# Per-tile norms in two attention layers, and the last stage's second token tile folded into the first convolution, of an eight-core decoder kernel

**Profiler page.** The page is one execution under the profiler, slowest core; times in us unless marked ns, Lnnn a source line. Parts: engine busy times, 40 slices in busy tenths (PEclk is TensorE's granted clock), DMA queues, the critical chain, the costliest instruction groups (busy, mean ns, idle before and its releaser), DMA issues.

```text
span 220.0 us, 9410 instructions; the slowest of 8 cores (219.3 to 220.0 us)
## 1 busy us (share of the span) xinstructions
PE 209.3 (95%) x4011; PEld 153.5 (70%) x4011; DVE 151.9 (69%) x440; ACT 134.4 (61%) x281; POOL 109.7 (50%) x143
## 2 busy tenths in 40 slices
PE   8999989999999999999989999999999999989994
PEld 5766757776777777777767667678677677766542
DVE  5456868876877776964977954785778339974754
ACT  3677778876878876857644644366467426582332
POOL 7468798897788798666468210200650024300200
PEclk9999999999999999999999999999999999999998
DMA  5911113222133223113112000000000000000000
GB/s 127 305 74 42 41 45 81 61 69 68 60 88 91 55 84 93 47 47 91 36 33 61 6 3 0 3 4 0 6 0 3 3 0 3 0 0 3 0 3 24
DMA packets 5657, 9.68 MB, mean 44 GB/s; under 512 B 624, under 2 KB 5104, under 8 KB 5616
## 3 DMA queue, kind: packets, MB, share of 16 engines
q1 hardware_dynamic: 5616, 9.08, 14.9%
HBM read 8.95 MB, written 0.13 MB: 41 GB/s over the span
## 4 chain that ended last, share of the span: by engine, by line
PE 80%; DVE 10%; ACT 5%; issue 3%; POOL 0%; ACTq 0%; DVEq 0%; POOLq 0%
PE psO L1817 13%; PE psS L1749 8%; PE psK L335 7%; PE psT L1766 6%; PE psK L344 6%; PE psV L335 5%; PE psO L344 5%; PE psT L1759 4%; PE psS L335 3%; PE psK L1699 2%; PE psT L335 2%; PE psS L617 2%; PE psQ L335 2%; DVE maxes L1534 2%; PE psQ L1865 2%
## 5 line engine op out<-in xcount | busy, mean ns | idle before, releaser
L1534 DVE TENSOR_REDUCE maxes<-psS 128x16 f32<-128x1024 f32 x31 | 37.8, 1219 | 16.5 <-PE psS L1749 14.9
L1749 PE MATMUL psS<-kx,qT 32*64 32x256 f32 x496 | 34.5, 385 | 0.1
L1766 PE MATMUL psT<-qx,kT 32*64 32x256 f32 x512 | 34.1, 376 | 0.1
L2070 POOL TENSOR_TENSOR qx<-qT,w_A 128x1024 f32<-128x1024 f32 x16 | 30.5, 1906 | 2.8 <-DVE maxes L1546 1.9
L2050 POOL TENSOR_TENSOR kx<-kT,w_A 128x1024 f32<-128x1024 f32 x14 | 26.5, 1893 | 8.4 <-ACT kT L1953 8.4
L1963 ACT ACTIVATE shifted<-psT 128x1024 f32<-128x1024 f32 x16 | 16.4, 1024 | 11.8 <-PE psT L1766 11.8
L1963 ACT ACTIVATE probs<-psT 128x1024 f32<-128x1024 f32 x16 | 16.4, 1023 | 11.4 <-PE psT L1766 11.4
L1817 PEld LDWEIGHTS psO<-vbd,shifted 128*64 128x64 f32 x512 | 16.3, 138 | 5.6 <-issue 5.6
L344 PE MATMUL psK<-ones 128*128 128x256 bf16 x148 | 18.7, 273 | 1.3 <-DVE tempered L763 0.8
L1817 PEld LDWEIGHTS psO<-vbd,probs 128*64 128x64 f32 x512 | 16.3, 138 | 5.1 <-issue 5.0
L1521 POOL TENSOR_TENSOR routerstd<-routevar,minus_half 128x2 f32<-128x2 f32 x7 | 5.0, 721 | 28.5 <-DVE routevar L1498 16.2
(11 more groups left out here) (402 smaller groups left out, 468.5 us busy)
## 6 DMA issues: line engine op xcount, KB each, us to landing
w_D<-weights_D SPq DMA_DIRECT2D x9, 237.0 KB, 2.7
w_F<-weights_F SPq DMA_DIRECT2D x6, 219.5 KB, 2.6
context<-ctx_T SPq DMA_DIRECT2D x2, 512.0 KB, 8.3
w_C<-weights_C SPq DMA_DIRECT2D x4, 209.5 KB, 2.7
x<-x_tiles SPq DMA_DIRECT2D x1, 640.0 KB, 6.7
w_E<-weights_E SPq DMA_DIRECT2D x3, 159.5 KB, 2.3
w_D<-weights_D SPq DMA_DIRECT2D x2, 237.5 KB, 2.9
w_C<-weights_C SPq DMA_DIRECT2D x2, 209.0 KB, 2.6
```

What stands on the lines that cost most here:

```text
L1534: nc.vector.tensor_reduce(maxes[:, k % 2, 2 * half:2 * half + 2, 0:2 * HG], scores[:, :].rearrange("p (g r m) -> p g r m", g=2, m=S), AX.X ...
L1749: last = nc.tensor.matmul(banks[g % 2][o:o + 64, n * 256:n * 256 + 256], qT4[rows_of(g), k % 4, batch(b)], kx2[rows_of(g), k % 2, :, batch ...
L1766: last = nc.tensor.matmul(psT[g % 2][64 * e:64 * e + 64, n * 256:n * 256 + 256], kT4[rows_of(g), k % 4, batch(2 * e + n)], qx2[rows_of(g), ...
L2070: nc.gpsimd.tensor_tensor(qx2[:, k % 2, :, :], bc(qT4[:, k % 4, :], 1, HG), bc(w("headmask"), 2, TOK), ALU.mult).then_inc(t.qx.sem, 1)
```

**Starting point.**

| | us |
|---|---|
| time, median of 3 runs | 221.92 (221.91 to 222.66) |
| profiled execution | 221.86 |
| its span on the slowest core (core 5) | 220.0 |
| spans of the 8 cores | 219.3 to 220.0 |
| busy: PE / DVE / ACT / POOL | 209.3 / 151.9 / 134.4 / 109.7 |

**Reference program.**

```python
def _layernorm(x, axis=-1, eps=1e-05):
    m = jnp.mean(x, axis=axis, keepdims=True)
    v = jnp.var(x, axis=axis, keepdims=True)
    return (x - m) / jnp.sqrt(v + eps)

def act_quant(x):
    scale = 127.0 / jnp.clip(jnp.max(jnp.abs(x), axis=-1, keepdims=True), 1e-05)
    return jnp.clip(jnp.round(x * scale), -128, 127) / scale

def _L1_ffn_ref(x, w1, conv_w, conv_b, w2):          # act_quant of tokens and hidden, ternary weights
    h = bit_linear(x, w1)                            # 128 -> 512
    h = depthwise_conv1d(h.transpose(0, 2, 1), conv_w, conv_b)   # 3 taps over the 64 tokens
    h = jax.nn.silu(h.transpose(0, 2, 1))
    return bit_linear(h, w2)                         # 512 -> 128
...
x = x + L0_attn(_layernorm(x))
x = x + L0_xattn(_layernorm(x), ctx_1024)
x = x + L0_ffn(_layernorm(x))       # experts
x = x + L1_attn(_layernorm(x))      # causal layer, 16 heads with 128-wide queries and keys
x = x + L1_xattn(_layernorm(x), ctx_1024)   # tempered layer: a temperature per head from score statistics
x = x + L1_ffn(_layernorm(x))       # convolved stage, the last
```

**Change tried.** In the causal and the tempered layer variance, power, norm, transpose and copy are done by token tile, with a signal for each: VectorE has one small `vareps` instruction for each tile, GpSimd one power for each. The transpose of the second tile goes to bank `psV` instead of `psK` (causal) or `psQ` (tempered). In the last stage the transpose of token tile 1 is issued within part 0 of the convolution, after the second tap, and the three dummy matmuls behind it are gone; ScalarE makes all three shifted copies of tile 1 before the Silu of tile 0; and the rounding (scale, add 1.5 * 2^23) of tile 1's second half is done by ScalarE, in its order before the copies of the transposed hidden values, while VectorE rounds and clips the first half.

```diff
@@ -133,6 +133,7 @@
         xn = xn2[:, 0, :, :]
         stats = sb("stats", [P, 2, 6])
         minus_round = sb("minus_round", [P, 1])
+        plus_round = sb("plus_round", [P, 1])
         carrier = sb("carrier", [P, 1])
         warm = sb("warm", [P, 1])
         mv = sb("mv", [P, 2, 2])
@@ -327,7 +328,7 @@
 
         def norm_signals(prefix="", times=1):
 
-            return signals("stats:2 aggr:2 vareps:1 rstd:1 normed:2 xT_ps:1", prefix, times)
+            return signals("stats:2 aggr:2 vareps:2 rstd:2 normed:2 xT_ps:2", prefix, times)
 
         def by_halves(to, weights, moving, start=True, stop=True):
 
@@ -347,8 +348,7 @@
 
             for t in range(2):
                 pe.wait_ge(n.normed.sem, n.normed.at(t + 1))
-                last = nc.tensor.transpose(psK[:, t * P:(t + 1) * P], xn[:, t, :], ident)
-            last.then_inc(n.xT_ps.sem, 1)
+                nc.tensor.transpose(normbanks[t][:, 0:P], xn[:, t, :], ident).then_inc(n.xT_ps.sem, 1)
 
         def pe_value_projection(pe, a):
 
@@ -361,8 +361,9 @@
 
         def act_tokens(act, a):
 
-            act.wait_ge(a.n.xT_ps.sem, a.n.xT_ps.at(1))
-            nc.scalar.activation(xT, psK[:, 0:TOK], ACT.Copy).then_inc(a.s.xT.sem, 1)
+            for t in range(2):
+                act.wait_ge(a.n.xT_ps.sem, a.n.xT_ps.at(t + 1))
+                nc.scalar.activation(xT[:, t * P:(t + 1) * P], normbanks[t][:, 0:P], ACT.Copy).then_inc(a.s.xT.sem, 1)
 
         def dve_values(dve, a):
 
@@ -499,16 +500,11 @@
             dve.wait_ge(n.stats.sem, n.stats.at(t + 1))
             nc.vector.bn_aggr(mv[:, t, :], stats[:, t, :]).then_inc(n.aggr.sem, 1)
 
-        def dve_tile_stats(dve, a, n, t):
-
-            dve_tile_moments(dve, a.s.res, n, t)
+        def dve_tile_stats(dve, res, n, t):
+
+            dve_tile_moments(dve, res, n, t)
             dve.wait_ge(n.aggr.sem, n.aggr.at(t + 1))
             nc.vector.tensor_scalar(vareps[:, t, :], mv[:, t, 1:2], EPS, None, ALU.add).then_inc(n.vareps.sem, 1)
-
-        def dve_variances(dve, n):
-
-            dve.wait_ge(n.aggr.sem, n.aggr.at(2))
-            nc.vector.tensor_scalar(vareps[:], mv[:, :, 1:2], EPS, None, ALU.add).then_inc(n.vareps.sem, 1)
 
         def pool_tile_rstd(pool, n, t):
 
@@ -519,7 +515,7 @@
         TAPS = (1, 0, 2)
         convbanks = ((psS[0], 0, HID), (psS[1], 0, HID // 2), (psT[0], HID // 2, HID))
         tokenbanks = (psK, psT[1])
-        normbanks = (psK, psQ)
+        normbanks = (psK, psV)
         hiddenTbanks = (psQ, psK, psT[1])
         outbanks, secondbanks, downbanks = (psV, psQ), (psV, psO), (psV, psO)
 
@@ -1050,6 +1046,8 @@
                 if lo == 0:
                     pe.wait_ge(f.xs.sem, f.xs.at(3 * t + n + 1))
                 last = by_halves(to[:, 0:hi - lo], xs[:, k, t * P:(t + 1) * P], taps[:, k, lo:hi], False, n == 2)
+                if t == 0 and n == 1:
+                    pe_tokens(pe, 1)
             last.then_inc(f.h_ps.sem, 1)
 
         def act_silu(act, t, part):
@@ -1096,7 +1094,7 @@
             dve_hidden_scale(dve, 1)
             dve_hidden_round(dve, 1, 0, half, 2)
             dve_hidden_clip(dve, 1, 0, half)
-            dve_hidden_round(dve, 1, half, HID, 3)
+            dve.wait_ge(f.silu.sem, f.silu.at(4))
             dve_hidden_clip(dve, 1, half, HID)
 
         def pe_hiddenT(pe, t, chunks, n):
@@ -1130,7 +1128,9 @@
 
         def dve_norm(dve, n):
 
-            norm_apply(dve, n, 0, tile_of(x, 0), xn, n.xT_ps, 0)
+            for t in range(2):
+                dve.wait_ge(n.rstd.sem, n.rstd.at(t + 1))
+                nc.vector.tensor_scalar(xn[:, t, :], x[:, t, :], mv[:, t, 0:1], rstd[:, t, :], ALU.subtract, ALU.mult).then_inc(n.normed.sem, 1)
 
         def wide_pe(pe, a):
 
@@ -1138,7 +1138,7 @@
             keep_clock(pe, 6)
             pe_norm_transposed(pe, a.n)
             keep_clock(pe, 5, psO)
-            pe.wait_ge(a.s.xT.sem, a.s.xT.at(1))
+            pe.wait_ge(a.s.xT.sem, a.s.xT.at(2))
             pe_project(pe, a, 0)
             pe_rowterm(pe, a)
             pe_wide_scores(pe, a, 0)
@@ -1191,8 +1191,7 @@
                 dve_heads_tile(dve, a, t)
             for t in range(2):
                 dve_residual_tile(dve, a, t)
-                dve_tile_moments(dve, a.s.res, E1.n, t)
-            dve_variances(dve, E1.n)
+                dve_tile_stats(dve, a.s.res, E1.n, t)
 
         def pool_blanks(pool):
 
@@ -1210,7 +1209,8 @@
 
             loaded(pool, "E")
             loaded(pool, "D")
-            norm_rstd(pool, a.n, 0, a.n.normed, 0)
+            for t in range(2):
+                pool_tile_rstd(pool, a.n, t)
             pool_plusbias(pool, a, a)
             pool_context(pool)
             pool_cmask(pool, a)
@@ -1225,9 +1225,7 @@
             keep_clock(pe, 13)
             pe.wait_ge(E1.n.vareps.sem, E1.n.vareps.at(1))
             keep_clock(pe, 13)
-            for t in range(2):
-                pe.wait_ge(E1.n.normed.sem, E1.n.normed.at(t + 1))
-                nc.tensor.transpose(normbanks[t][:, 0:P], xn[:, t, :], ident).then_inc(E1.n.xT_ps.sem, 1)
+            pe_norm_transposed(pe, E1.n)
             keep_clock(pe, 2, psO)
             for t in range(2):
                 pe.wait_ge(E1.s.xT.sem, E1.s.xT.at(t + 1))
@@ -1267,9 +1265,7 @@
 
         def tempered_act(act):
 
-            for t in range(2):
-                act.wait_ge(E1.n.xT_ps.sem, E1.n.xT_ps.at(t + 1))
-                nc.scalar.activation(xT[:, t * P:(t + 1) * P], normbanks[t][:, 0:P], ACT.Copy).then_inc(E1.s.xT.sem, 1)
+            act_tokens(act, E1)
             for t in range(2):
                 act.wait_ge(e.q_ps.sem, e.q_ps.at(t + 1))
                 nc.scalar.activation(qT[:, t * P:(t + 1) * P], psT[t][:, 0:P], ACT.Identity, bias=w("E_bq")).then_inc(e.q.sem, 1)
@@ -1311,7 +1307,7 @@
                 dve_guarded_heads_tile(dve, E2, t)
             for t in range(2):
                 dve_residual_tile(dve, E2, t)
-                dve_tile_stats(dve, E2, fn, t)
+                dve_tile_stats(dve, E2.s.res, fn, t)
 
         def experts_pe(pe):
 
@@ -1345,8 +1341,7 @@
             dve_mean(dve)
             for t in range(2):
                 dve_down_residual(dve, t)
-                dve_tile_moments(dve, c.res, causal.n, t)
-            dve_variances(dve, causal.n)
+                dve_tile_stats(dve, c.res, causal.n, t)
 
         def convolved_pe(pe):
 
@@ -1362,8 +1357,6 @@
             pe_tokens(pe, 0)
             keep_clock(pe, 3, psO)
             pe_conv(pe, 0, 0)
-            pe_tokens(pe, 1)
-            keep_clock(pe, 3, psO)
             pe_conv(pe, 1, 1)
             pe_conv(pe, 1, 2)
             pe_hiddenT(pe, 0, range(HC), 1)
@@ -1381,12 +1374,14 @@
             for k in TAPS:
                 act_shift(act, 0, k)
             nc.scalar.activation(warm[:], minus_round[:], ACT.Silu)
-            act_shift(act, 1, TAPS[0])
-            act_shift(act, 1, TAPS[1])
+            for k in TAPS:
+                act_shift(act, 1, k)
             act_silu(act, 0, 0)
-            act_shift(act, 1, TAPS[2])
             act_silu(act, 1, 1)
             act_silu(act, 1, 2)
+            act.wait_ge(f.hstep.sem, f.hstep.at(4))
+            nc.scalar.activation(hr[:, 1, half:HID], hs[:, 1, half:HID], ACT.Identity, bias=plus_round[:],
+                                 scale=hinv[:, 1:2]).then_inc(f.silu.sem, 1)
             act_hiddenT(act, 0, 0, HID, 1)
             act_hiddenT(act, 1, 0, half, 2)
             act_hiddenT(act, 1, half, HID, 3)
@@ -2238,11 +2233,11 @@
         weighing = f"tr:{G} pv:{G + 1} recip:2 heads:2 headsT_ps:2 headsT:2 out_ps:2 plus:1 res:2 "
         causal = named({
             "pack": "D", "scale": D ** -0.5, "exponents": shifted, "probs": probs, "n": norm_signals(),
-            "s": signals(f"xT:1 q_ps:{H // 2} q:{H} scores:{H} row_ps:1 row:1 cmask:{G} masked:{G} rowmax:{G} shift:{G} exp:{G} "
+            "s": signals(f"xT:2 q_ps:{H // 2} q:{H} scores:{H} row_ps:1 row:1 cmask:{G} masked:{G} rowmax:{G} shift:{G} exp:{G} "
                          f"v_ps:1 v:2 pT:{G} " + weighing), "tbank": (psT[0], psT[1], psK, psQ)})
         E1 = named({
             "pack": "E", "scale": DH ** -0.5, "exponents": shifted, "probs": probs,
-            "n": signals("stats:2 aggr:2 vareps:1 rstd:1 normed:2 xT_ps:2"),
+            "n": norm_signals(),
             "s": signals(f"xT:2 scores:{G} rowmax:{G} shift:{G} exp:{G}")})
         E2 = named({
             "pack": "E", "scale": 0.5, "exponents": tempered, "probs": tempered,
@@ -2294,6 +2289,7 @@
             nc.gpsimd.memset(guards[:, 0:1], EPS).then_inc(init.half.sem, 1)
             nc.gpsimd.memset(guards[:, 1:2], EPS * EPS).then_inc(init.half.sem, 1)
             nc.gpsimd.memset(minus_round[:], -ROUND).then_inc(init.half.sem, 1)
+            nc.gpsimd.memset(plus_round[:], ROUND).then_inc(init.half.sem, 1)
             nc.gpsimd.memset(maxes[:], 0.0).then_inc(init.parts.sem, 1)
             pool_blanks(pool)
```

(5 more changed lines are left out.)

**Forecast.** One chain sets each end, in the two norms through TensorE's dummy matmuls; 0.22 + 0 + 0.33 + 0.20 = 0.75 us, about 0.8 with overlap, below 221.92 gives 221.1 us, range 220.4 to 221.7.

**Outcome.** Change in run time: -0.39%.

| | before | after |
|---|---|---|
| time, median, us | 222.09 (20 runs) | 221.19 (20 runs) |
| ratio after / before, 95% interval | | 0.9961 (0.9953 to 0.9970) |
| profiled execution: spans of the 8 cores, us | 219.3 to 220.0 | 218.2 to 219.7 |
| median of the 8 spans, us | 219.6 | 218.65 |

What follows compares the result with a forecast made beforehand.

Steps and rivals of the forecast that it cites:

- Causal norm: Causal layer's two transposes, 0.50 us as the second waits for its tile: 0.2 to 0.25 us go, the rest TensorE-bound.
- Tempered norm: Tempered layer: 26 dummies (2.94 us) fill TensorE until the normed tiles come, so a finer norm gains 0.
- Convolution of tile 1: Last stage: transpose moved between taps still costs its time, but the 0.33 us behind it go; VectorE passes about 0.33.
- Rounding on ScalarE: Last stage: takes 0.27 us out of VectorE's chain, but ScalarE's back-to-back copies limit the gain to 0.20 us.
- overlap: Between ScalarE's instructions: perhaps 0.1 us more gained, on top of the 0.75 us sum.
- The feared table load: Last stage: ScalarE's Identity after Silu needs a 1.28 us load on the last chain, making about 222.4 us; slower 0.05.

**Why the prediction was right in its total and wrong in some of its reasons.**

**The main cause.** The kernel became 0.87 us faster (0.67 to 1.04) by the 0.33 us of the causal norm and the 0.66 us of the last stage, 0.99 in all, read on each of the eight cores: 4.22 to 3.89 us from the context's matmuls to the row term, and 10.52 to 9.86 us from the first convolution to the last residual. The last stage's part splits in two by the kernel that has only the rounding back on VectorE, with 10.18 us: 0.34 for the transpose of tile 1 between the taps with its copies behind it, 0.32 for the rounding on ScalarE. With the last stage put back whole the norm's stretch kept its 0.33 and the last one was 10.52 again. The time of that kernel, 221.97 us against 222.10 (ratio 0.9985 to 1.0004), is too coarse for 0.33 us, but its mean core span is 0.28 us shorter (0.17 to 0.40) than before.

**Causal norm: forecast 0.22, measured 0.33.** The prediction had the two transposes start when TensorE's six dummies are done, the second one wait for its tile, and all that follows bound by TensorE. The second transpose's wait was there and went: the two took 0.50 us and now take 0.22. But the term was too small, and the timelines point at the other two steps, alike on all eight cores. The first transpose waited too: its weight load stood idle for 0.20 us until the first normed tile came, and it started 2.19 us after the context's matmuls; now the tile is there, no such wait is left, and it starts after 2.11. That is 0.08 to 0.09 us. And behind the transposes the projection's first weight load follows the end of ScalarE's copy of the normed tiles by 0.05 to 0.06 us in both kernels (core 4: 155.35 and 155.41 before, 155.55 and 155.60 after), while the five dummies that the chain names there end at 155.42 and 155.66. From the first transpose to the projection it was 1.12 us and is 0.86. The chain puts the remaining 0.05 elsewhere, between the projection and the row term (1.07 to 1.02). Matmul ends are modelled, and no kernel without either group of dummies was run, so the 0.33 is shown and its split is not.

**Tempered norm: forecast 0, measured 0.** The stretch is 4.63 us in both kernels, since the 26 dummies fill 2.94 us whatever the norm does. That they hide a gain, and how large, was shown by taking six away: the changed kernel then gained 0.60 us and ran in 220.59 us, the kernel before gained 0.09. So 0.51 us of what the change did stayed unused behind dummies.

**Convolution of tile 1: forecast 0.33 and measured 0.34, but for the wrong reason.** The prediction said that the three dummies behind the transpose cost 0.33 us and that dropping them gives it back. The kernel before without these three took 10.51 us for the stretch, as with them: TensorE then idled for ScalarE's first shifted copy. The dummies' end and the copy's end had merely fallen together. What gives the time is the early transpose: the copies are made during the third tap (done at 210.74, the tap ends at 211.13), so that TensorE goes from tile 0 to tile 1 without a stop. TensorE did not have to wait for it there, as forecast: in core 7's timeline the tokens of tile 1 were quantised at 209.68 and the transpose began at 209.77, within 0.1 us of the second tap's end. What the early transpose gives without the new order of the copies (the third one ahead of tile 0's Silu) was not measured by itself. The convolution gained more than came through: the Silu of the second half starts 0.44 us earlier after the first convolution's start (6.28 to 5.84, core 4), the largest value of it only 0.33 (6.70 to 6.37), because VectorE is still clipping tile 0. The prediction named this place but took it to pass on a full 0.33; that the limit leaves just 0.33 of 0.44 is luck, and it is why the term came out.

**Rounding on ScalarE: forecast 0.20, with perhaps 0.1 for overlap; measured 0.32.** The limit named was right: ScalarE runs its last two copies one after the other. But the sum took 0.39 us from one start to the next, and it is 0.28. The overlap of 0.10 us was put down as a perhaps; it belongs in the term. The transposes of this last half were done at 216.58 on core 7, 0.07 us before the copy's start at 216.65; in the kernel with the rounding on VectorE the same copy starts 0.03 behind them. So the two limits nearly meet, and a faster ScalarE would have gained some 0.04 us more, an estimate from these two. The Trainium skill, ScalarE: Activation LUTs, section What ACT_TABLE_LOAD costs, says that ACTIVATEs issued back to back overlap by about 93 ns; the trace agrees, with copies of 0.38 us that start 0.28 apart.

**The feared table load did not come.** The rival was a function load of 1.28 us for Identity behind Silu. The trace of the changed kernel has its only load of this stage where it was, ahead of the first Silu, and the rounding follows with none. The Trainium skill, ScalarE: Activation LUTs, section Table sets: the hidden batching unit, says that cheap functions such as copy and identity are in every set; this trace agrees, and by it the rival deserved almost no chance.

**The total.** The forecast terms gave 0.75, or about 0.8 with some overlap; the stretches measured 0.99 and the time 0.87 us. Two terms were too small by about 0.11 each, the causal norm and the rounding. The whole time does not tell 0.8 from 0.99: its interval is 0.37 us wide, and the cores reach the changed part up to 1.5 us apart in one execution.

**What to carry to other kernels.**

When dummies and a real wait end at the same moment, the chain names only one of them: ask what the engine would wait for without them before pricing their removal. The idle time in the weight loads' rows of the timeline shows such a second wait, as with the 0.20 us in the causal norm. Dummy work of fixed length ahead of a wait has to be cut along with the work that it covers, or the gain stays hidden: here a norm by tile that was worth 0.51 us with 20 dummies was worth 0 with 26. And a transpose put between two taps pays through the engine behind it, which can work while TensorE goes on.

**What the runs showed of the hardware beyond what I had expected.**

- A 128x256 Identity on ScalarE from SBUF to SBUF, with bias and scale both read from a column in SBUF, took 0.60 us; a 128x256 copy from PSUM with neither took 0.38. The next instruction started 0.51 us after the first one's start. The Trainium skill, ScalarE: Activation LUTs, section What ACT_TABLE_LOAD costs, gives 186 ns plus 0.833 ns for each element and some 93 ns for each operand that is a `[128,1]` pointer, an estimate of 0.585 and 0.40 us here; the trace agrees with both within 0.02 us.
- GpSimd's power took 0.70 us for both tiles' column (128x2) and 0.55 to 0.61 for one (128x1): splitting it costs some 0.45 us more of GpSimd's time in each norm, off the chain in the changed kernel, though the second power is on it (0.61 us) once six dummies are gone.
- With six of the 26 dummies fewer in the changed kernel the granted clock stayed at 0.998 to 1.000 of full speed, that is at 2.4 GHz.
